# A new order of the start of a gated attention layer, and a mask of 50 rows

## The edit

The transfer of x of token half 0 is issued first, then the context and the K/V and Q weights of block 0; x of half 1 comes behind the weights of block 1. Half 0 is normalised, turned and projected alone, and its scores of block 0 are computed; V of block 1, the turns of half 1 and its Q projection come behind them, in slots 0 and 1. The split of Wq block 1 moves to slots 0 and 1, and block 2 joins the blocks whose peaks are found with an "M" unit. ScalarE takes one of the two sequences per half that GpSimd normalised. The causal mask, added to the scores by a matmul, is written as a product of 50 rows for each half of the keys, once on partitions 0 to 49 and once on 64 to 113.

```diff
-        mask = region_m[0:S, :].bitcast(BF16).rearrange("p (b k) -> p b k", b=HB)
+        mask = region_m[:].bitcast(BF16)
+        mask_keys = mask[:, 0:HB * SH]
+        mask_rows = mask[:, HB * SH:HB * SH + 2 * S].rearrange("p (r t) -> p r t", r=2)
...
         MAX_V = (NJOB, "M", 0)
-        job_slot = {4 * (c - 2): c for c in range(2, KC)} | {9 + 2 * o: KC + o for o in range(KC)}
-        slot_units = {-2: [(0, "K", 0), (0, "K", 1), (0, "V", 0), (0, "V", 1), (1, "K", 0), (1, "K", 1),
-                           (1, "V", 0), (1, "V", 1), (0, "M", 0)],
-                      -1: [(0, "Q", 0), (1, "M", 0), (0, "Q", 1)]}
-        for c in range(1, KC):
+        NFIRST = 3
+        job_slot = {4 * (c - 2): c for c in range(NFIRST, KC)} | {9 + 2 * o: KC + o for o in range(KC)}
+        slot_units = {-2: [(0, "K", 0), (0, "K", 1), (0, "V", 0), (0, "V", 1), (0, "M", 0), (1, "K", 0),
+                           (1, "K", 1)],
+                      -1: [(0, "Q", 0)], 0: [(1, "V", 0), (1, "V", 1)], 1: [(0, "Q", 1), (1, "M", 0)], 2: [(1, "Q", 0), (2, "M", 0)],
+                      3: [(1, "Q", 1)]}
+        for c in range(2, KC):
             s = 4 * (c - 1)
-            slot_units[s] = [(c, "K", 0), (c, "K", 1)] if c > 1 else []
+            slot_units[s] = [(c, "K", 0), (c, "K", 1)]
             slot_units[s + 1] = [(c, "Q", 0)]
             slot_units[s + 2] = [(c, "Q", 1)]
-            slot_units[s + 3] = [(c, "V", 0), (c, "V", 1)] if c > 1 else []
+            slot_units[s + 3] = [(c, "V", 0), (c, "V", 1)]
         slot_units[MEAN_SLOT].append(SUM_W1)
         slot_units[4 * (KC - 1)] = slot_units.pop(4 * (KC - 1) - 2)
         slot_units[4 * (KC - 1) - 2] = slot_units.pop(4 * (KC - 1) - 3)
-        slot_units[3] = [MAX_V] + slot_units[3]
+        slot_units[4] = [MAX_V] + slot_units[4]
...
+            load_x(0)
             sp.dma_start(ctx_sb[:], ctx_t).then_inc(ctx_in, 16)
             load_wkv(0)
+            load_wq(0)
             load_wkv(1)
-            load_x(0)
-            load_wq(0)
             load_x(1)
             load_wq(1)
+            sp.wait_ge(consts_made, 6)
+            sp.dma_start(mask[HD:HD + SH, :], mask[0:SH, :]).then_inc(mask_in, 16)
             sp.dma_start(gates[:, 0:1], g_attn).then_inc(g_in, 16)
...
-            pool.affine_select(out=mask, in_=mask, compare_op=ALU.is_ge, fill=BIG, base=0,
-                               pattern=[[0, HB], [-1, S]], channel_multiplier=1).then_inc(consts_made, 1)
+            for r in range(2):
+                rows = mask_rows[0:HD, r]
+                pool.affine_select(out=rows, in_=rows, compare_op=ALU.is_ge, fill=0.0, base=r * SH - 1,
+                                   pattern=[[-1, S]], channel_multiplier=1).then_inc(consts_made, 1)
+            keys = mask_keys[0:HD].rearrange("p (b k) -> p b k", b=HB)
+            pool.affine_select(out=keys, in_=keys, compare_op=ALU.not_equal, fill=BIG, base=0,
+                               pattern=[[0, HB], [-1, SH]], channel_multiplier=1).then_inc(consts_made, 1)
...
+            def ln1_norm(half):
+                act.wait_ge(ln1_ready, half + 1)
+                b = NORM_ACT[half]
+                nc.scalar.activation(x_rows[:, b, :], x_rows[:, b, :], ACT.Identity, bias=tiny[:, 6, b:b + 1],
+                                     scale=tiny[:, 2, b:b + 1]).then_inc(x_normed_act, 1)
...
-            copy_unit(0, "K", 0)
-            copy_unit(0, "K", 1)
             ln1_sums(0)
-            copy_v(0, 0)
             ln1_sums(2)
-            copy_v(0, 1)
             ln1_root(0)
-            copy_unit(1, "K", 0)
-            copy_unit(1, "K", 1)
-            ln1_sums(4)
-            copy_v(1, 0)
-            copy_v(1, 1)
+            ln1_norm(0)
+            for half in range(2):
+                copy_unit(0, "K", half)
+            for half in range(2):
+                copy_v(0, half)
             for m in range(3):
                 copy_xn(m)
+            split_hi(0)
+            for m in range(3, 5):
+                copy_xn(m)
+            for half in range(2):
+                copy_unit(1, "K", half)
+            for m in range(5, KC):
+                copy_xn(m)
+            ln1_sums(4)
             ln1_root(1)
-            split_hi(0)
-            for m in range(3, 2 * KC):
+            ln1_norm(1)
+            copy_unit(0, "Q", 0)
+            for half in range(2):
+                copy_v(1, half)
+            for m in range(KC, 2 * KC):
                 copy_xn(m)
...
+            def minima(g):
+
+                dve.wait_ge(scores_done, g + 1)
+                nc.vector.tensor_reduce(least[:, g % 4, :],
+                                        score_bank(g)[0:S, 0:HALF].rearrange("p (b k) -> p b k", b=HB),
+                                        AX.X, ALU.min).then_inc(min_done, 1)
...
             ln1_stats(1)
             ln1_stats(3)
             ln1_norm(0)
+            ctx_magnitude()
             dve.wait_ge(consts_made, 4)
             largest(0)
             ln1_stats(5)
+            scale(0)
+            for m in range(3):
+                xn_low(m)
             ln1_stats(6)
-            scale(0)
+            for m in range(3, 5):
+                xn_low(m)
+            split_lo(0)
+            for m in range(5, KC):
+                xn_low(m)
             ln1_stats(7)
             ln1_norm(1)
-            for m in range(4):
-                xn_low(m)
-            split_lo(0)
-            for m in range(4, 2 * KC):
+            for g in range(2):
+                minima(g)
+            for m in range(KC, 2 * KC):
                 xn_low(m)
             largest(1)
-            scale(1)
-            split_lo(1)
...
+                if s == 1:
+                    scale(1)
+                    largest(2)
+                    split_lo(1)
...
                 if c == 0:
                     pe.wait_ge(consts_made, 4)
                     pe.wait_ge(x_normed, HB // 2 * (half + 1))
-                    pe.wait_ge(x_normed_pool, HB // 2 * (half + 1))
-                if m >= 5:
+                    pe.wait_ge(x_normed_pool, half + 1)
+                    pe.wait_ge(x_normed_act, half + 1)
+                if 5 <= m < KC:
                     pe.wait_ge(xn_lo, m - 4)
+                if m >= KC:
+                    pe.wait_ge(xn_lo, max(KC, m - 2))
                 for b in range(HB):
-                    last = nc.tensor.transpose(bank[3 + m % 5][:, b * S:(b + 1) * S],
+                    last = nc.tensor.transpose(x_bank(m)[:, b * S:(b + 1) * S],
...
                     if c == 0:
-                        pe.wait_ge(xn_lo, KC * (half + 1))
+                        pe.wait_ge(xn_lo, KC * half + max(ks) + 1)
...
                 if q == 0:
-                    pe.wait_ge(xn_lo, 2 * KC)
+                    pe.wait_ge(xn_lo, KC)
...
-                for h in range(2):
-                    nc.tensor.matmul(score_bank(2 * q + h)[0:S, 0:HALF], ident_b[0:S, 0:S],
-                                     mask.rearrange("p b k -> p (b k)"), start=True, stop=False)
+                if q == 0:
+                    pe.wait_ge(consts_made, 6)
+                    pe.wait_ge(mask_in, 16)
+                for r in range(2):
+                    for h in range(2):
+                        masked = score_bank(2 * q + h)[0:S, 0:HALF].rearrange("p (b k) -> p b k", b=HB)
+                        rows = slice(HD * h, HD * h + SH)
+                        nc.tensor.matmul(masked[:, :, r * SH:(r + 1) * SH], mask_rows[rows, r, :], mask_keys[rows],
+                                         start=(r == 0), stop=False)
...
             for unit in slot_units[-2]:
+                if unit[1] == "M":
+                    for m in range(5):
+                        turn_x(m)
                 project(*unit)
-            for m in range(KC + 4):
+            for m in range(5, KC):
                 turn_x(m)
-            for n in range(4):
-                project(0, "Q", 0, range(n, n + 1))
-                turn_x(KC + 4 + n)
-            project(0, "Q", 0, range(4, KC))
-            project(0, "Q", 1, range(4))
-            project(1, "M", 0)
-            project(0, "Q", 1, range(4, KC))
+            for part in (range(5), range(5, KC)):
+                project(0, "Q", 0, part)
             for s in range(NGROUP + 3):
                 if s < NGROUP and s % 2 == 0:
...
+                if s == 0:
+                    for m in range(KC, 2 * KC):
+                        turn_x(m)
```

More of the change, by code:

```diff
@@ L35 @@
 HB = B // 2
+SH = S // 2
 KC = H // P
@@ L160, in flamingo_layer @@
         x_rest_in = [sem(f"x_rest_in{half}") for half in range(2)]
-        ctx_in, g_in = (sem(n) for n in ("ctx_in", "g_in"))
+        ctx_in, g_in, mask_in = (sem(n) for n in ("ctx_in", "g_in", "mask_in"))
         xT_in = [sem(f"xT_in{r}") for r in range(4)]
@@ L171, in flamingo_layer @@
         ln1_act, ln1_var, ln1_sd, ln1_ready, x_normed = sems("ln1_act ln1_var ln1_sd ln1_ready x_normed")
```

(70 more changed lines are left out.)

## The program it belongs to

```python
x = x + tanh(g_xattn) * xattn(layernorm(x), ctx, Wq, Wkv_expand, Wout)
x = x + tanh(g_ffn) * ffn(layernorm(x), w1, w2)

# xattn: 16 heads of 64; only the first 100 context tokens are seen under the causal mask
qp = q @ Wq.T;  k, v = split(latent_kv @ Wkv_expand.T)
scores = where(causal, q k / sqrt(64), min);  out = softmax(scores) v;  return out @ Wout.T
# ffn: both products with rows of x quantised to int8 levels, weights to -1, 0, 1
h = gelu(bitlinear(x, w1));  return bitlinear(h, w2)
```

## The kernel as it stood

| | before |
|---|---|
| median of 3 runs | 463.17 us (462.88 to 463.76) |
| the profiled execution | 462.29 us, span 460.4 us |
| mean granted TensorE clock | 0.981 of full |
| TensorE busy | 431.1 us (94%) |
| VectorE busy | 276.5 us (60%) |
| ScalarE busy | 267.2 us (58%) |
| GpSimd busy | 151.8 us (33%) |
| DMA | 92.18 MB, mean 200 GB/s |

### One profiled run, no edit

One profiled execution on the slowest core, in us unless ns is written; L12 is line 12 of the kernel. 1 busy time (PEld: TensorE's weight loads), 2 busy tenths in 40 slices (PEclk: granted clock), 3 DMA queues, 4 the chain that ended last, 5 costly groups with the idle time before them and its releaser, 6 DMA issues.

```text
span 460.4 us, 8059 instructions
## 1 busy us (share of the span) xinstructions
PE 431.1 (94%) x2948; PEld 265.6 (58%) x2948; DVE 276.5 (60%) x577; ACT 267.2 (58%) x596; POOL 151.8 (33%) x145
## 2 busy tenths in 40 slices
PE   5849989999999998898999999999979999999996
PEld 2636656776866675665566654544534466655553
DVE  1796786869797877732226626798876764112222
ACT  1844779786878999964578945578755640000000
POOL 1220012111476889510001021777657760000000
PEclk9976999999999999999999999999998999999999
DMA  8971398996288887897398441588897972010101
GB/s 231 245 292 46 136 329 291 345 357 237 66 327 301 300 296 264 275 353 258 112 362 275 165 138 47 181 212 266 177 237 208 248 118 76 35 53 37 38 37 38
DMA packets 51807, 92.18 MB, mean 200 GB/s; under 512 B 29720, under 2 KB 31768, under 8 KB 51640
## 3 DMA queue, kind: packets, MB, share of 16 engines
q1 hardware_dynamic: 51768, 91.67, 62.8%
HBM read 81.82 MB, written 3.28 MB: 185 GB/s over the span
## 4 chain that ended last, share of the span: by engine, by line
PE 57%; DVE 15%; POOL 9%; ACT 7%; issue 6%; DMA 4%; SPq 1%; ACTq 0%; POOLq 0%; DVEq 0%
PE pair L1257 21%; PE pair L1466 19%; PE pair L1429 7%; POOL region_i L561 6%; DMA region_w<-x_tok 3%; DVE region_w L970 2%; DVE h_part L1136 2%; POOL region_i L581 2%; PE bank L1344 2%; ACT region_aw L790 2%; PE pair L1289 2%; DMA stage<-w 2%; POOL region_q L597 1%; ACT region_w L672 1%; ACT region_q L719 1%
## 5 line engine op out<-in xcount | busy, mean ns | idle before, releaser
L561 POOL TENSOR_SCALAR region_i<-stage,wtot 128x1024 int16<-128x1024 f32 x64 | 78.9, 1243 | 49.0 <-DVE region_w L970 25.9
L1429 PE MATMUL pair<-region_w,region_q 128*128 128x512 fp8e4 (+1 forms) x448 | 89.5, 383 | 1.2 <-ACT region_aw L790 1.1
L1257 PE MATMUL pair<-region_x,region_w 128*128 128x400 f16 x384 | 71.0, 338 | 1.5 <-DVE region_w L898 1.5
L1257 PE MATMUL pair<-region_aw 128*128 128x400 f16 x384 | 66.8, 333 | 1.5 <-ACT region_h L659 1.5
L1429 PEld LDWEIGHTS pair<-region_w,region_q 128*128 128x128 bf16 (+1 forms) x448 | 39.4, 99 | 47.9 <-issue 2.5
L597 POOL TENSOR_TENSOR region_q<-region_q,srcp 100x400 f32<-100x400 f32 x32 | 29.8, 931 | 98.4 <-DVE srcp L1030 98.4
L1257 PEld LDWEIGHTS pair<-region_x,region_w 128*128 128x128 f16 x384 | 36.7, 99 | 29.7 <-issue 3.9
L1257 PEld LDWEIGHTS pair<-region_aw 128*128 128x128 f16 x384 | 37.2, 98 | 27.9 <-issue 1.7
L684 ACT ACTIVATE region_i<-stage 128x1024 bf16<-128x1024 f32 x45 | 47.9, 1065 | 5.4 <-DMA stage<-w 3.8
L1225 DVE TENSOR_TENSOR region_q<-pair,region_q 128x384 f32<-128x384 f32 (+1 forms) x16 | 9.2, 574 | 61.0 <-PE pair L1466 58.2
L1466 PE MATMUL pair<-region_aw,region_w 128*128 128x416 bf16 x256 | 45.2, 339 | 0.0
(11 more groups left out here) (166 smaller groups left out, 632.3 us busy)
## 6 DMA issues: line engine op xcount, KB each, us to landing
stage<-w SPq DMA_DIRECT2D x120, 512.0 KB, 4.7
region_w<-wq SPq DMA_DIRECT2D x8, 512.0 KB, 4.8
region_w<-wout SPq DMA_DIRECT2D x8, 512.0 KB, 4.5
region_x<-x_t SPq DMA_DIRECT2D x4, 800.0 KB, 7.3
region_w<-x_tok SPq DMA_DIRECT2D x8, 384.0 KB, 13.0
region_w<-wkv SPq DMA_DIRECT2D x8, 256.0 KB, 4.8
out_t<-region_q SPq DMA_DIRECT2D x8, 208.0 KB, 1.9
out_t<-region_q SPq DMA_DIRECT2D x8, 192.0 KB, 1.9
```

The costliest lines, as they stand in the source:

```text
L561: nc.gpsimd.tensor_scalar(wint[:, int_slot(t), :], stage_tile(n), wtot[:, p // 2, 2:3], 0.0, ALU.mult, ALU.add).then_inc(w_int, 1)
L1257: last = nc.tensor.matmul(out, wk[a], xk[b], start=(k == first and n == 0), stop=(k == final and n == 2))
L1429: last = nc.tensor.matmul(out[g * REST:g * REST + w, :], x, w1_q[:, j:j + 4, kk, :], start=(kk == 0), stop=(kk == KC - 1))
```

## A guess before measuring

The prediction took TensorE (94% busy) to bound the kernel. The start at -1.5 us and the mask, counted at 2 us less, gave 459.7 us, range 454.5 to 464.5; faster 0.69, within 0.2% 0.13, slower 0.18.

## On the chip

The edit cost 2.2% of the run time.

The changed kernel takes 471.73 us against 462.39 us before (medians of 6 runs each): the ratio is 1.0218, with a 95% interval of 1.0184 to 1.0251. The profiled execution took 470.31 us with a span of 468.6 us.

What follows compares the result with a forecast made beforehand.

Steps and rivals of the forecast that it cites:

- K starts about 5.3 us later.: Start: x of half 0 (1.64 MB, 6.7 us at 244 GB/s) goes first, so K starts about 5.3 us later.
- The 6.8 us gap and its slow clock go, and about 4 us of waiting come back.: Before a transpose of x: 6.8 us gap and some 4 us from slow clock go; about 4 us waiting returns.
- The sum of the start, -1.5 us.: Start: 5.3 us later K plus 4 waiting, less 6.8 gap and 4 slow clock, gives -1.5 us.
- The mask gives 2 us.: Attention: two mask matmuls of 0.17 us become four half-width, two at once; -2.7 us over 16 times, 2 counted.
- The named way to the other side: First projections: longer idle start brings the clock to 0.50, their 9 us take 18, time 468 us; slower 0.18.

## Looking back

### Why the prediction was wrong

The forecast was 459.7 us, a gain; the changed kernel takes 471.73 us against 462.39 us.

The main cause of the slowdown is a pause in the queue of transfers, about 6 of the 9.3 us by the runs. The prediction put it at nothing: its sum has no term for what waits for the work that it moves. The change moves the split of Wq block 1 behind the first scores, where it ends at 56.1 us instead of 50.0 us. The transfer of Wq block 3 overwrites that block and so waits for the split, and all transfers behind it in the program wait too: the first w1 tile of attention went at 56.5 us instead of 53.5 us, 5.8 us after its buffer was free. ScalarE and VectorE, which read these tiles between their softmax work, then waited 6.2 and 7.1 us up to the fourth pair of scores (0.8 and 1.2 us before), and TensorE behind them 2.3 us, with the clock at 0.50 from 70.5 to 73.9 us. With only that transfer moved behind three tiles, the changed kernel took 465.59 us, 6.1 us less; the same move in the kernel before made it 3 us slower, and holding the tiles there for 4.5 us brought it to 469.35 us. The Trainium skill says, in "DMA: Bandwidth & Descriptors", section "Anatomy of one DMA — SWDGE (gpsimd) path", that a transfer's semaphore wait takes place on the sequencer that issues it, ahead of dispatch. The trace agrees: from 30.8 to 56.1 us that sequencer issued nothing.

- **"K starts about 5.3 us later."** It started 7.94 us later (13.69 against 5.75 us): a size too small. The forecast had 6.7 us for x and took 1.4 us off without a row for it; none of that came. By 13.69 us 238 GB/s x 13.69 us = 3.26 MB had moved, 0.54 MB more than x of half 0, context and the K/V block have together (1.64 + 0.82 + 0.26 = 2.72 MB). So transfers issued behind the K/V block had moved in part as well, and the start paid for them too.
- **"The 6.8 us gap and its slow clock go, and about 4 us of waiting come back."** The gap went. But between the first K projection and the second pair of scores TensorE was idle for 4.48 + 4.07 = 8.55 us, twice the 4 us forecast: 2.1 us for the split of Wq block 0, 2.3 us for the Q copy that stands behind the normalising of half 1, 1.9 us for the copy of the second Q, 2.2 us in and behind the turns of half 1, where three banks go to and fro between ScalarE and VectorE. The kernel before had 8.9 us of idle time in that part. So the gap changed its places, and only the slow clock was won, in this part: TensorE's work up to the second pair took 3.9 us less for the same units. Behind the second pair a slow clock came back (0.87 and 0.88 on average, where it had been 1.00).
- **The sum of the start, -1.5 us.** At equal work the changed kernel reaches the second pair of scores 3.7 us late: 7.9 us of start, less 0.4 us of idle time and 3.9 us of work. With that one transfer moved behind three tiles it is still 0.3 to 1.0% slower than the kernel before; that remainder fits the start (2.4 us late at the second pair in its profile), and was not taken apart further. The late start is not all of it: the old order of transfers in the changed kernel gave 474.21 us, with TensorE at work from 6.1 us on and then waiting 6.5 us, since ScalarE's new program waits for x first. The same order of transfers alone on the old programs gave 468.45 us, since they wait for K first. Order of transfers and programs have to fit each other.
- **"The mask gives 2 us."** The mechanism was right: the mask matmuls of the two row halves began at the same time, and the seventh pair of scores became 0.32 us shorter; over three pairs without a gap it was 0.22 us each. The Trainium skill, in "TensorEngine Tiling (Array Packing)", section "Key Properties", says that different tiles can load and multiply in parallel, and the trace agrees. But the kernel before with this mask alone took 464.15 us, 0.1% less to 0.6% more than without it: from the eleventh pair to the sixteenth, where ScalarE was busy for 90% of the time, TensorE's idle time rose from 4.85 to 8.46 us. The profile of the changed kernel has 8.53 us in that stretch; with the one transfer moved behind three tiles and the same mask it was 5.77 us, so the size of this loss varies, and no run shows what sets it. That step took TensorE's busy share for the bound of attention as a whole.
- **The named way to the other side**, a slow clock in the first projections, was no price of the change: the first eight K matmuls did run at half speed, 5.70 us where the same eight took 2.90 us at 24.50 us, but in the kernel before they did so too (5.43 and 2.85 us), after 5.75 us of idleness instead of 13.69 us. The forecast's 9 us more were about 0.3 us. The slow time of the change lies elsewhere: after waits of 1.9 and 1.4 us close together the granted clock fell to a mean of 0.68 from 55 to 60 us.

### What to carry to other kernels

When work moves later, look for everything that waits for it, the queue of transfers above all: a transfer that waits for a buffer holds every transfer behind it in the program, wanted or not. Read a start from two sides, what each engine has first in its program and what lands first; an order that helps with one program hurts with another. Work taken off the busiest engine is worth something only in the stretches where no other engine is nearly as busy.

### What the runs showed of the hardware that was not expected

Transfers issued behind a small one had moved in part before it landed: in the changed kernel the first K/V block, 0.26 MB, issued at 3.48 us, landed 10.17 us later, when 0.54 MB more had moved than all transfers up to and with it have together. Wq of block 0, issued next at 4.12 us, landed behind it, at 15.3 us. The row is from the chain of waits of the changed kernel:

```profile
3.48 10.17 DMA region_w<-wkv
```

A granted clock of 1.00 in a window need not be a clock that was recorded: in both kernels the first K matmuls took about twice the time of later ones (5.70 against 2.90 us, and 5.43 against 2.85 us) ahead of the first record of the clock. After the first record it fell to 0.50 from 56.8 to 60.2 us, behind waits of 1.9 and 1.4 us close together (the two before 56.28 us).
